# A neighbour sum in two fp32r parts instead of three bf16 parts, and other PSUM banks for the second graph's middle part

## The diff under test

The second neighbour sum takes two parts of h in fp32r instead of three in bf16, so `part3` and ScalarE's `part2` go, and `near2`/`near2b` have four pieces a graph, not six. The parts are put in the k packs of the attention, and the mask in the q packs, as fp32r; GpSimd copies it there from the bf16 mask (`late.ones`), once the attention of that graph has read its packs. The middle part of graph 1 uses ring banks 0 and 2 (`M[1]`) where it used `A`; the banks of graph 1's attention sum and late part change with it, and its first transposes no longer wait for graph 0's last weight copy. The semaphore of the relation masks is now one per graph. The order of the pieces on all engines is changed in many places; of the lists only some lines are shown.

```diff
-        h_parts = [[big_b[g][:, 2 + i // 2, (i % 2) * 256:(i % 2) * 256 + 256].bitcast(BF16)
-                    .rearrange("p (t c) -> p t c", t=TILES) for i in range(3)] for g in range(GRAPHS)]
+        h_parts = [[k_packs[g][:, i, :].rearrange("p (t c) -> p t c", t=TILES) for i in range(2)] for g in range(GRAPHS)]
+        is_one = q_packs
...
-        ring = [ctx.enter_context(nc.psum_tensor(f"ring{i}", [P, 512], F32))[:, :] for i in range(OWN)]
+        ring_pair = ctx.enter_context(nc.psum_tensor("ring_pair", [P, 2, 512], F32))
+        ring_one = ctx.enter_context(nc.psum_tensor("ring_one", [P, 512], F32))
+        ring = [ring_pair[:, 0, :], ring_one[:, :], ring_pair[:, 1, :]]
...
+        mid_pair = [A_pair, ring_pair]
+        M = [A, [ring[0], ring[2]]]
...
-        gat_bank = [B, [C_bank[:, :], ring[2]]]
-        late_bank = [[B[0], B[1], ring[1]], [ring[0], C_bank[:, :], ring[2]]]
+        gat_bank = [B, [C_bank[:, :], A[1]]]
+        late_bank = [[B[0], B[1], ring[1]], [A[0], C_bank[:, :], A[1]]]
...
                 if what == "turn_ctx":
                     pe.wait_ge(ctx_copied, g * 2 + 2)
-                    if g:
-                        pe.wait_ge(gat_pT_in, g * 4)
-                    else:
+                    if g == 0:
...
-                    pe.wait_ge(h_split[half], g * 4 + (1, 3, 4)[k])
+                    pe.wait_ge(h_split[half], g * 2 + (k + 1))
                     if n == 0:
                         pe.wait_ge(pre_ready[to], g * 2 + 1)
+                        pe.wait_ge(one_copied, g + 1)
                     for it in tiles_of(half):
                         last = nc.tensor.matmul(near_bank(g, to)[:, ns(to)], h_parts[g][k][:, it, :],
-                                                codes[g][:, it, ns(to)], start=(it == 0 and k == 0),
-                                                stop=(it == TILES - 1 and k == 2))
-                    if n == 5:
+                                                is_one[g][:, it, ns(to)], start=(it == 0 and k == 0),
+                                                stop=(it == TILES - 1 and k == 1))
+                    if n == 3:
                         last.then_inc(near_done[to], 1)
...
-                if what == "part2":
-                    act.wait_ge(h_split[h], g * 4 + 2)
-                    nc.scalar.activation(h_parts[g][1][:, ts(h), :], h_rest[g][:, ts(h), :],
-                                         ACT.Copy).then_inc(h_split[h], 1)
...
-                    nc.vector.scalar_tensor_tensor(h_rest[g][:, ts(n), :], act_out[g][:, ts(n), :], -1.0,
+                    nc.vector.scalar_tensor_tensor(h_parts[g][1][:, ts(n), :], act_out[g][:, ts(n), :], -1.0,
                                                    h_parts[g][0][:, ts(n), :], ALU.add, ALU.subtract).then_inc(h_split[n], 1)
-                if what == "part3":
-                    dve.wait_ge(h_split[n], g * 4 + 3)
-                    nc.vector.tensor_tensor(h_parts[g][2][:, ts(n), :], h_rest[g][:, ts(n), :],
-                                            h_parts[g][1][:, ts(n), :], ALU.subtract).then_inc(h_split[n], 1)
...
+                if what == "ones":
+
+                    pool.wait_ge(one_mask, g + 1)
+                    pool.wait_ge(exped, (g + 1) * SCORE_TILES)
+                    nc.gpsimd.tensor_copy(is_one[g][:, :, :], codes[g][:, :, :]).then_inc(one_copied, 1)
...
 POOL_PROGRAM = order("""
     next.adj.0@1 attn.mask.0@0 attn.mask.1@0 attn.mask.2@0 attn.mask.4@0 attn.mask.5@0 attn.mask.6@0 mid.x.0@0
-    attn.mask.0@1 mid.x.0@1 mid.x1.0@0 mid.x1.1@0 attn.mask.2@1 attn.mask.4@1 attn.mask.6@1 mid.x1.0@1 mid.y2.0@0
-    mid.x1.1@1 mid.y2.0@1
+    attn.mask.0@1 mid.x.0@1 mid.x1.0@0 attn.mask.2@1 mid.x1.1@0 late.ones.0@0 attn.mask.4@1 attn.mask.6@1
+    late.ones.0@1 mid.x1.0@1 mid.y2.0@0 mid.x1.1@1 mid.y2.0@1
```

More of the change, by code:

```diff
@@ L86 @@
[L86 to L90, removed]
@@ L91 @@
-    late.agg.1@0 mid.wo.1@1 mid.turn_z.0@1 late.aggb.0@0 mid.ff1.0@1 late.aggb.1@0 mid.ff1.1@1 mid.turn_z.1@1
+    mid.turn_z.1@0 attn.S.14@1 attn.S.15@1 mid.ff1.1@0 mid.ff1.2@0 mid.ff2.0@0 mid.ff1.3@0 mid.ff2.1@0 attn.M.1@1
+    mid.ff2.2@0 mid.ff2.3@0 attn.T.7@1 attn.V.1@1 attn.T.8@1 attn.T.9@1 attn.V.2@1 attn.T.10@1 mid.turn_y1.0@0
+    mid.turn_y1.1@0 attn.T.11@1 mid.gat_right.0@0 attn.T.12@1 attn.T.13@1 mid.gat_right.1@0 attn.V.3@1 attn.T.14@1
+    attn.T.15@1 mid.gat_h.0@0 mid.gat_h.1@0 attn.V.4@1 attn.V.5@1 attn.V.6@1 attn.V.7@1 mid.gat_turn.0@0
@@ L95 @@
[L95 to L104, removed]
+    mid.gat_right.1@1 late.turn_y3.0@0 mid.gat_right.0@1 late.turn_y3.1@0 late.near1.0@0 late.root.0@0 mid.gat_h.0@1
@@ new lines @@
+    mid.gat_h.1@1 late.near1b.0@0 late.near1b.1@0 late.near1.1@0 mid.gat_turn.0@1 mid.gat_turn.1@1 late.near_w.1@0
+    late.near_w.0@0 mid.gat_sum.0@1 mid.gat_turn.2@1 mid.gat_sum.1@1 late.turn_h1.1@0 late.turn_h1.0@0 late.near2.0@0
+    late.near2b.0@0 late.near2.1@0 late.near2.2@0 late.near2b.1@0 mid.gat_turn.3@1 late.near2b.2@0 late.near2.3@0
+    mid.gat_sum.2@1 mid.gat_sum.3@1 late.near2b.3@0 late.root.1@0 late.near_w.3@0 late.near_w.2@0 late.agg.0@1
+    late.agg.1@1 late.agg.2@1 late.aggb.0@1 late.aggb.1@1 late.rel.0@1 late.agg.3@1 late.rel.1@1 late.aggb.2@1
@@ L105 @@
+    late.aggb.3@1 late.rel.2@1 late.rel.3@1 late.turn_y3.0@1 late.turn_y3.1@1 late.near1b.0@1 late.near1.0@1
+    late.near1.1@1 late.root.0@1 late.near1b.1@1 late.near_w.0@1 late.near_w.1@1 late.turn_h1.0@1 late.near2b.0@1
+    late.near2.0@1 late.turn_h1.1@1 late.near2.1@1 late.near2b.1@1 late.near2.2@1 late.near2.3@1 late.root.1@1
+    late.near2b.2@1 late.near2b.3@1 late.near_w.2@1 late.near_w.3@1
 """)
 ACT_PROGRAM = order("""
-    next.proj.2@0 next.proj.0@1 next.proj.1@1 attn.M.0@0 attn.T.0@0 attn.T.1@0 next.spread.0@1 attn.T.2@0 attn.T.3@0
@@ L118 @@
[L118 to L127, removed]
@@ L128 @@
-    late.rstd.0@1 late.rstd.1@1 late.high.0@1 late.high.1@1 late.y3.0@1 late.near.0@1 late.near.1@1 late.elu.0@1
-    late.elu.1@1 late.part1.0@1 late.part1.1@1 late.part2.0@1 late.part2.1@1 late.h1.0@1 late.near.2@1 late.near.3@1
-    late.elu.2@1 late.elu.3@1 late.rstd.2@1 late.rstd.3@1
+    mid.rstd.3@0 attn.T.15@1 attn.T.16@1 mid.rstd.4@0 attn.T.17@1 mid.rstd.5@0 attn.T.18@1 attn.T.19@1 mid.y1.0@0
+    attn.T.20@1 attn.T.21@1 attn.T.22@1 mid.y1.1@0 attn.T.23@1 attn.T.24@1 attn.T.25@1 attn.T.26@1 attn.T.27@1
@@ new lines @@
+    mid.score.0@0 attn.T.28@1 attn.T.29@1 attn.C.0@1 attn.T.30@1 mid.h.0@0 mid.score.1@0 mid.score.2@0 attn.T.31@1
+    mid.h.1@0 mid.gat_exp.0@0 mid.gat_exp.1@0 mid.gat_turn.0@0 mid.score.3@0 mid.gat_turn.1@0 mid.gat_exp.2@0
+    attn.C.1@1 mid.gat_exp.3@0 mid.gat_turn.2@0 mid.rstd.6@0 mid.gat_turn.3@0 mid.high.0@0 mid.back.0@1 mid.back.1@1
+    mid.rstd.7@0 mid.rstd.0@1 mid.high.1@0 mid.z.0@1 late.agg.0@0 mid.rstd.1@1 mid.ff1.0@1 mid.ff1.1@1 late.agg.1@0
+    mid.z.1@1 mid.ff1.2@1 mid.rstd.2@1 mid.ff1.3@1 late.degree.0@0 mid.rstd.3@1 late.agg.2@0 late.agg.3@0 mid.rstd.4@1
@@ new lines @@
+    mid.rstd.5@1 late.degree.0@1 mid.y1.1@1 late.rstd.0@0 late.rstd.1@0 mid.y1.0@1 late.high.0@0 late.high.1@0
+    late.y3.0@0 mid.score.0@1 mid.score.1@1 mid.score.2@1 mid.score.3@1 mid.h.0@1 mid.gat_exp.0@1 mid.h.1@1
+    mid.gat_exp.1@1 late.near.1@0 mid.gat_turn.0@1 late.near.0@0 mid.gat_turn.1@1 mid.gat_exp.2@1 late.elu.1@0
+    late.elu.0@0 late.part1.1@0 late.part1.0@0 mid.gat_exp.3@1 late.h1.0@0 mid.gat_turn.2@1 mid.rstd.6@1
+    mid.gat_turn.3@1 late.near.2@0 mid.high.0@1 late.near.3@0 mid.rstd.7@1 mid.high.1@1 late.elu.2@0 late.elu.3@0
@@ L131 @@
+    late.agg.0@1 late.rstd.2@0 late.agg.1@1 late.rstd.3@0 late.agg.2@1 late.agg.3@1 late.rstd.0@1 late.rstd.1@1
+    late.high.0@1 late.high.1@1 late.y3.0@1 late.near.0@1 late.near.1@1 late.elu.0@1 late.elu.1@1 late.part1.0@1
+    late.part1.1@1 late.h1.0@1 late.near.2@1 late.near.3@1 late.elu.2@1 late.elu.3@1 late.rstd.2@1 late.rstd.3@1
 """)
@@ L147 @@
[L147 to L151, removed]
@@ new lines @@
+    late.rel_mask.1@0 attn.S.31@1 mid.resid.2@0 mid.stats.2@0 mid.moments.2@0 late.is_one.0@0 mid.apply.2@0
+    mid.resid.3@0 mid.stats.3@0 mid.moments.3@0 mid.resid.4@0 mid.stats.4@0 mid.apply.3@0 mid.moments.4@0
+    mid.resid.5@0 mid.stats.5@0 mid.moments.5@0 mid.apply.4@0 mid.apply.5@0 mid.el.0@0 mid.gat_max.0@0 mid.gat_max.1@0
+    mid.gat_max.2@0 mid.gat_max.3@0 mid.el.1@0 attn.no_edge.0@1 mid.gat_top.0@0 mid.leaky.0@0 mid.leaky.1@0
+    mid.gat_top.1@0 mid.leaky.2@0 late.rel_mask.0@1 late.is_one.0@1 late.rel_mask.1@1 mid.leaky.3@0 mid.gat_inv.0@0
@@ new lines @@
+    late.rel_mask.2@1 mid.resid.6@0 mid.stats.6@0 mid.moments.6@0 mid.ctx.0@1 mid.gat_inv.1@0 mid.apply.6@0
+    mid.ctx.1@1 mid.low.0@0 mid.resid.7@0 mid.resid.0@1 mid.stats.7@0 mid.moments.7@0 mid.stats.0@1 mid.moments.0@1
+    mid.apply.7@0 mid.apply.0@1 mid.low.1@0 mid.resid.1@1 mid.stats.1@1 mid.moments.1@1 late.rel_mask.2@0
+    mid.apply.1@1 late.rel_mask.3@1 mid.resid.2@1 mid.stats.2@1 mid.moments.2@1 late.rel_mask.3@0 mid.apply.2@1
```

(39 more changed lines are left out.)

82 lines of the change are left out of this document (33 added, 49 removed).

## What the kernel has to compute

```python
mask_aug = aug_adj == 1
mask_punct = (punct_graph == 1) & (aug_adj != 1)
def conv(x, w_rel, w_root, b):
    out = jnp.einsum('bnd,de->bne', x, w_root) + b
    for r in range(R):
        agg = jnp.einsum('bij,bid->bjd', masks[r], x) / deg[r]
        out = out + jnp.einsum('bjd,de->bje', agg, w_rel[r])
    return out
h = jax.nn.elu(conv(encoded_spans, w_rel1, w_root1, b1))
h = jax.nn.elu(conv(h, w_rel2, w_root2, b2))
x = _layernorm(x + h)
```

## The kernel as it stood

| | before |
|---|---|
| time, median of 3 runs | 185.27 us (185.26 to 201.2) |
| time of the profiled execution | 185.32 us |
| its span, slowest core | 183.5 us |
| span of the other cores | 182.4 to 183.3 us |
| PE busy | 161.8 us, 88% |
| DVE busy | 144.1 us, 79% |
| ACT busy | 115.0 us, 63% |
| POOL busy | 74.9 us, 41% |

### One profiled run, no edit

One profiled execution on the slowest core, in us unless ns is written; L12 is line 12 of the kernel. 1 busy time (PEld: TensorE's weight loads), 2 busy tenths in 40 slices (PEclk: granted clock), 3 DMA queues, 4 the chain that ended last, 5 costly groups with the idle time before them and its releaser, 6 DMA issues. The chain is left out here.

```text
span 183.5 us, 3126 instructions; the slowest of 8 cores (182.4 to 183.5 us)
## 1 busy us (share of the span) xinstructions
PE 161.8 (88%) x1004; PEld 99.5 (54%) x1004; DVE 144.1 (79%) x461; ACT 115.0 (63%) x269; POOL 74.9 (41%) x88
## 2 busy tenths in 40 slices
PE   7875998889999999999699997999589999979750
PEld 2232525435444464693234784887469995747540
DVE  4279979869999889989859798668888879355674
ACT  2262117977783778847699855776879964434732
POOL 5596003997999897783672002800000002000000
PEclk9998559999999999999999999999969999999996
DMA  6891939600000000000000000000000000100001
GB/s 115 78 175 37 150 80 264 254 0 0 2 5 0 2 0 4 0 0 0 0 5 0 0 2 4 0 0 4 2 0 0 0 4 0 57 0 2 4 0 57
DMA packets 2464, 5.99 MB, mean 33 GB/s; under 512 B 400, under 2 KB 912, under 8 KB 2192
## 3 DMA queue, kind: packets, MB, share of 16 engines
q0 software_dynamic: 720, 2.10, 8.3%
q1 hardware_dynamic: 1584, 3.43, 5.9%
q10 hardware_dynamic: 144, 0.26, 0.4%
HBM read 7.36 MB, written 0.52 MB: 43 GB/s over the span
## 5 line engine op out<-in xcount | busy, mean ns | idle before, releaser
L1406 POOL TENSOR_TENSOR probs<-probs,allowed 128x512 f32<-128x512 f32 x40 | 47.2, 1214 | 21.6 <-ACT probs L931 21.0
L1132 DVE CUSTOM_DVE_ANT_0 ring<-ring,barred 128x512 f32<-128x512 f32 x42 | 28.7, 713 | 3.6 <-PE ring L639 3.3
L931 ACT ACTIVATE probs<-ring 128x512 f32<-128x512 f32 x37 | 20.7, 600 | 8.1 <-PE ring L672 5.5
L1132 DVE CUSTOM_DVE_ANT_0 B_bank<-B_bank,barred 128x512 f32<-128x512 f32 x22 | 15.2, 711 | 3.3 <-PE ring L639 1.7
L931 ACT ACTIVATE probs<-B_bank 128x512 f32<-128x512 f32 x27 | 15.5, 602 | 3.4 <-PE B_bank L672 1.8
L639 PE MATMUL ring<-k_pack,q_pack 64*128 64x512 f32 x42 | 15.2, 496 | 2.6 <-DVE maxima L1132 1.9
L687 PE MATMUL C_bank<-probs,values 128*32 128x512 f32 x128 | 16.6, 603 | 0.7 <-POOL probs L1406 0.7
L1431 POOL TENSOR_TENSOR skip<-state,rows 128x512 f32<-128x512 f32 x2 | 3.0, 1500 | 32.5 <-DVE state L1159 32.5
L1159 DVE TENSOR_SCALAR state<-state,moments,rstd 128x128 f32<-128x128 f32 x40 | 13.7, 388 | 1.8 <-ACT rstd L1032 1.5
L1029 ACT ACTIVATE log_var<-moments,eps_tile 128x2 f32<-128x2 f32 x24 | 7.0, 292 | 10.0 <-DVE moments L1148 9.9
L662 PE MATMUL ring<-q_pack,k_pack 64*128 64x512 f32 x37 | 12.4, 452 | 0.2 <-DVE maxima L1132 0.2
(11 more groups left out here) (296 smaller groups left out, 429.6 us busy)
## 6 DMA issues: line engine op xcount, KB each, us to landing
wts<-weights SPq DMA_DIRECT2D x1, 1216.0 KB, 8.4
codes<-adj POOLq DMA_DIRECT2D x4, 256.0 KB, 7.1
codes<-adj POOLq DMA_DIRECT2D x1, 1024.0 KB, 9.4
rows<-vec_rows SPq DMA_DIRECT2D x1, 576.0 KB, 5.9
x_b<-x SPq DMA_DIRECT2D x2, 256.0 KB, 9.1
out<-state SPq DMA_DIRECT2D x4, 128.0 KB, 1.7
...
```

The source lines that it names most:

```text
L931: nc.scalar.activation(probs[slot % 4][:, j, :], bank_of(g, "T", n), ACT.Exp, scale=SCALE).then_inc(exped, 1)
L1132: nc.vector.tensor_tensor_reduce(out=bank, in0=bank, in1=barred[g][:, t, :], scale=1.0, scalar=-3e38, op0=ALU.add, op1=ALU.max, accum_out= ...
L1406: nc.gpsimd.tensor_tensor(probs[n % 4][:, j, :], probs[n % 4][:, j, :], allowed[:, n % TILES, :], ALU.mult).then_inc(masked, 1)
```

## Forecast, written ahead of the run

TensorE was taken to bound both stretches with the second neighbour sums: 185.27 - 1.76 (sums) - 0.5 (banks and order) + 0.3 (late masks) = 183.3 us, range 181.3 to 185.0 us.

## Measured

The edit cost 2.6% of the run time.

| | before | after |
|---|---|---|
| time, median | 185.69 us | 190.34 us |
| ratio to before | | 1.026, 95% interval 1.018 to 1.034 |
| time of the profiled execution | 185.32 us | 191.04 us |
| its span, slowest core | 183.5 us | 189.2 us |
| span of the other cores | 182.4 to 183.3 us | 185.6 to 188.2 us |

A forecast was written before the change was run, and what follows sets the result against it.

The forecast's parts named there:

- the one on the order of the pieces: Second graph's middle part: its first transposes (0.97 us), behind 1.15 us of attention sums, ordered earlier, hide about 0.5 us.
- The cast on GpSimd: GpSimd's mask copy per graph: some 4.8 us against a 3.73 us idle gap; the second graph's falls into long idle time.
- late masks: Second graph's masks on GpSimd come about 1 us late behind the copy; most is absorbed, 0.3 us charged.
- the sign: GpSimd's copy was counted as a cost, 0.3 us added to the time.
- The fp32r sum: Second neighbour sum on TensorE: 16 matmuls for 24, at 0.11 us each, save 0.88 us a graph, 1.76 us in all.
- the prediction's other way: Second neighbour sum: 184 ns fp32r loads do not hide, 2.94 us replace 2.64 us a graph; with late masks about 187 us.
- 1.76 + 0.5 us: Gains forecast: 1.76 us from both graphs' second neighbour sums, 0.5 us from the second graph's transposes ordered earlier.
- The banks: Ring banks free the second graph's middle part from the first graph's last weight copy; earlier transposes hide about 0.5 us.

## Review

### Why the prediction was wrong

**The step that failed** is the one on the order of the pieces. The prediction took the reordering as a gain of half a microsecond (the second graph's transposes moved ahead of the attention sums, since their banks were free) and looked no further at the lists. The new order is the main cause of the slowdown: with the two fp32r parts, the casts and the new banks all in place, but the old lists on all engines, the kernel took 186.4 us, 1.0004 times the kernel before (0.997 to 1.004); with the new lists 1.026 times. The old lists with only two pieces of TensorE's moved to the new order were 2.0% slower. What the loss is made of, in the stretch between the first graph's attention norm and its graph attention, where a chain of VectorE norms makes y1, the input of that attention:

- TensorE (2.7 of the 3.7 us lost up to the first maxima) has the transposes of y1, which wait for that chain, ahead of score matmuls that are ready. It was idle for 2.53 us in place of 1.33 us when that was the only change, its granted clock fell and the same fp32r matmul took 0.63 us in place of 0.39 us. Three score pieces, not two, then stood between the transposes and the last gat_right, the matmul whose result VectorE needs for its first maxima, and VectorE waited 4.2 to 5.6 us for it in place of 2.4 us.
- GpSimd (of the other 1.1 us, 0.7 us came back with its list alone put back) has a mask earlier, and its cast starts in step with VectorE's work on the residual. VectorE's pairs of operations took 1.81 and 2.34 us in place of 0.60 us each. Not all of that is lost, since a hold-up that is removed can come back one operation later: with both casts cut, the norm that makes y1 took 3.63 us beside a mask, in place of 1.29 us, and y1 was done only 0.1 us earlier.

Either fault alone keeps the whole loss: put right alone, TensorE's and ScalarE's pieces brought back 0.2% and GpSimd's 0.6%, both within the noise, and the mean span of all cores did not move (186.7 and 186.8 us, 186.7 us with neither). Together they brought back 1.6% of 2.6% (184.4 us). One reason is in the traces: with TensorE's and ScalarE's pieces alone put right, a mask stretched the norm of y1 to 2.78 us and y1 was done 1.7 us later than in the kernel after, which ate what TensorE had won. The last 1% was not traced to one piece by a run; the traces put most of it on the two casts, which stretch VectorE operations behind the first maxima.

**The cast on GpSimd.** The prediction priced it by GpSimd's own time, 4.8 us against an idle gap of 3.73 us, and charged 0.3 us for late masks. It took 1.89 us and fitted the gap. Its real price was VectorE, held up for about 1.7 us by each cast, and what of that reaches the end depends on what stands behind it: with the casts added to the kernel before, unread, the time was 1.0004 times before (0.997 to 1.003). In the changed kernel cutting both brought back 0.9% of the slowest core's time, 1.9 us of the mean span, and the second cast, which the prediction put into idle time of GpSimd at no cost, was the one that held up the output of the first graph's graph attention, by 1.2 us. So the sign was right by luck, the mechanism was not, and it is not the main cause.

**The fp32r sum.** The prediction let 16 matmuls of 0.11 us take the place of 24, 0.88 us less a graph. That was mis-sized. The lines of the second neighbour sum in the kernel after (source view, core 1: min/median/max in ns, first and last start):

```profile
L860 PEld LDWEIGHTS ring_one<-q_pack,k_pack x8: 186/188/189, 151.0 to 153.0; 128*128 128x128 f32 x8
L860 PE MATMUL ring_one<-q_pack,k_pack x8: 278/281/384, 151.0 to 153.1; 128*128 128x256 f32 x8
```

The bf16 matmul took 272 ns and its load 98 ns. The loads of 188 ns do hide for the most part, so the prediction's other way, in which they do not and the sum gets longer, fell too; but two matmuls now hold TensorE for 0.24 us in place of 0.22 us, and for 0.32 us at the start of a run of them. In the chain of waits of the kernel after, on its slowest core, near the last graph's end:

```profile
177.93 0.51 PE C_bank L860 x2
178.43 0.24 PE A_pair L860 x2
178.67 0.22 PE A_pair L557 x2
178.89 0.24 PE A_pair L860 x2
179.13 0.24 PE C_bank L860 x2
179.37 0.48 PE A_pair L860 x4
179.84 0.99 PE A_pair L563 x8
180.83 0.48 PE C_bank L860 x4
```

the sum's pieces add up to 0.51 + 3 x 0.24 + 2 x 0.48 = 2.19 us; those of the chain before to 2.81 us. That is 0.6 us saved, not 0.88. For the first graph, with the old lists, the pieces took 2.15 us in place of 2.62 us (24 x 0.109), and 0.28 us of that went into a new wait of TensorE: the next relation sum stood ready to start before VectorE had made the low part of its input. From y2 to the last norm the kernel after won 0.7 us in all, of the 1.76 + 0.5 us that I had put down for the sum and the banks. With the old lists that stretch is 0.4 us shorter than before (median over the cores), the casts take back 0.2 us ahead of it, and what is left is below what the runs can tell (interval of plus or minus 0.4%). By the Trainium skill, "TensorE: Matmul & The Clock Gate", section "Weight-path perf modes — Fast Weight Load (FWL) and DoubleRow", the fast weight load needs an input type that is not FP32; loads of 188 ns for fp32r beside 98 ns for bf16 fit, if fp32r counts as FP32.

**The banks.** No run has the new banks without the rest. In the run with the old lists they did no harm; whether they bring anything stays open.
